# Attention's row maxima in groups of 4, 8 and 16 from a table, with 12 maxima ahead of the loop in place of 28

## The diff under test

The groups come from a table. The first group has 8 quarters, the next six have 4, the next six 8, and the remaining eleven 16: 24 groups in place of 16. The prologue computes 12 maxima, with the transpose of the first group behind 10 of them, and then the scores of quarters 0 to 3 alone. In the loop `issued(q)` quarters of maxima are out after step q: five in every four steps, so that two stand in one step of four, until the look-ahead is 28 at step 63; from there on it is as before. The parts of a group up to quarter 80 are made when its last maximum is out, and transposed two quarters later. A group that isn't four whole heads is put under the queries by three DMAs in place of one. The order of all maxima and transposes in the two pairs of banks comes from a list. A group's parts are split on GpSimd ahead of that step's low half, where they stood behind it. The low halves and the output's part of the loop are unchanged.

```diff
@@ -1569,6 +1569,7 @@
     G = HG
     TC = T // P
     AHEAD, MAXAHEAD = 4, 7
+    FIRST = 12
     RING = 8
     FULL = (3,)
     SIDE = P // 2
@@ -1655,51 +1656,81 @@
             return [(b, h, u) for h in range(NH) for u in range(4)]
 
         LAST = B - 1
-        EARLY = 4 * MAXAHEAD
-        GROUP = 4 * G
-        LATE = 5
-        SPLIT_AT, TURN_AT = 5, GROUP + LATE + GROUP - EARLY
+        QUARTERS = B * NH * 4
+        MaxGroup = namedtuple("MaxGroup", "k b g h0 h1 end lag split")
+        bounds = [0] + list(range(8, 32, 4)) + list(range(32, 80, 8)) + list(range(80, QUARTERS + 1, 4 * G))
+        groups = [MaxGroup(k, m // (4 * NH), m // (4 * G) % G, m // 4 % G, (end - 1) // 4 % G + 1, end,
+                           2 if end <= 80 else 5, 0 if end <= 80 else 2)
+                  for k, (m, end) in enumerate(zip(bounds, bounds[1:]))]
+
+        def issued(q):
+
+            return min(FIRST + 5 * (q + 1) // 4, q + 1 + 4 * MAXAHEAD)
+
+        def maxima_at(q):
+
+            return range(issued(q - 1), min(issued(q), QUARTERS))
+
+        def first_step(n):
+
+            return next(q for q in range(QUARTERS + 1) if issued(q - 1) >= n)
+
+        turns = {x.k: first_step(x.end + x.lag) for x in groups[1:]}
+        splits = {x.k: first_step(x.end + x.split) for x in groups[1:]}
+
+        def turned_at(q):
+
+            return [x for x in groups[1:] if turns[x.k] == q]
+
+        def split_at(q):
+
+            return [x for x in groups[1:] if splits[x.k] == q]
+
+        def maxima_of_prologue():
+
+            return [("max", m) for m in range(groups[0].end + groups[0].lag)] + [("rows", 0)] + [
+                ("max", m) for m in range(groups[0].end + groups[0].lag, FIRST)]
+
+        order = maxima_of_prologue()
+        for q in range(QUARTERS):
+            order += [("rows", x.k) for x in turned_at(q)] + [("max", m) for m in maxima_at(q)]
+        place_of = {item: place for place, item in enumerate(order)}
+
+        def parts_of(x):
+
+            return 1 if x.h1 - x.h0 == G else 3
+
+        def loaded_with(x):
+
+            return 16 * sum(parts_of(y) for y in groups[:x.k + 1] if y.g == x.g)
+
+        def quarter(m):
+
+            return m // (4 * NH), m // 4 % NH, m % 4
+
+        def step_of(b, h, u):
+
+            return (b * NH + h) * 4 + u
 
         def within(b, h):
 
             return not (isinstance(b, int) and b > LAST)
 
...
+        def banks_of(item):
+
+            return psM[:, place_of[item] % 2, :, :]
+
+        def rows_of(x):
+
+            return banks_of(("rows", x.k))[:, 0, 0:P // 2].bitcast(BF16)
+
+        def wait_free(pe, item):
+
+            place = place_of[item]
+            if place < 2:
                 return
...
+            kind, n = order[place - 2]
+            pe.wait_ge(n_copied if kind == "rows" else maxed, n + 1)
 
         with nc.Block() as block:
             @block.sync
@@ -1708,11 +1739,16 @@
                     load_queries(sp, b, g, queries_dram, qst, loaded)
                     load_keys_values(sp, b, g, keys_dram, values_dram, kst, vst, kv_loaded)
 
-                def put_max(b, g):
-
-                    sp.wait_ge(n_copied, b * G + g + 1)
-                    sp.dma_start(qst[KR:AR, g, :, :].rearrange("r h (u s) -> r (h u) s", u=4),
-                                 nrows[:, :]).then_inc(max_loaded[g], 16)
+                def put_max(x):
+
+                    sp.wait_ge(n_copied, x.k + 1)
+                    if parts_of(x) == 1:
+                        sp.dma_start(qst[KR:AR, x.g, :, :].rearrange("r h (u s) -> r (h u) s", u=4),
+                                     nrows[:, :]).then_inc(max_loaded[x.g], 16)
+                        return
+                    for r in range(3):
+                        sp.dma_start(qst[KR + r:KR + r + 1, x.g, x.h0:x.h1, :].rearrange("r h (u s) -> r (h u) s", u=4),
+                                     nrows[(r * G + x.h0) * 4:(r * G + x.h1) * 4, :]).then_inc(max_loaded[x.g], 16)
 
                 def prepare_output(h):
 
@@ -1747,8 +1783,9 @@
                         if b == 1 and h == 6:
                             sp.wait_ge(bo_split, 5)
                             sp.dma_start(o.brows[:, :], bparts[:, :, :]).then_inc(o.brows_loaded, 16)
-                        if h % G == 1 and (due := group_at(b, h - 1, 0, 0)):
-                            put_max(*due)
+                        for q in range(step_of(b, h, 0), step_of(b, h, 4)):
+                            for x in turned_at(q):
+                                put_max(x)
                         sp.wait_ge(copied_out, b * NH + h + 3)
                         for r in range(2):
                             rows = slice(r * SIDE, r * SIDE + HD)
@@ -1760,7 +1797,7 @@
 
                 for i in range(2):
                     sp.sem_inc(stored[i], 64)
-                put_max(0, 0)
+                put_max(groups[0])
                 for b in range(B):
                     batch(b)
                 for i in range(2):
@@ -1775,20 +1812,20 @@
                         nc.gpsimd.tensor_tensor(low[:, low_slot(h, u), :, :], e32[:, slot(h, u), :, :], upper(h, u),
                                                 ALU.subtract).then_inc(lo_pool, 1)
 
-                def max_parts(b, g):
-
...
+                    k, hs = x.k, slice(x.h0, x.h1)
+                    pool.wait_ge(maxed, x.end)
+                    if k > 0:
                         pool.wait_ge(n_xposed, k)
...
+                    m, zeros = nmax[:, x.g % 2, hs, :], nparts[:, 3, hs, :]
+                    nc.gpsimd.tensor_tensor(nparts[:, 0, hs, :], m, zeros, ALU.subtract).then_inc(n1_done, 1)
...
                 nc.gpsimd.memset(nparts[:, :, :, :], 0.0).then_inc(zeros_set, 1)
@@ -1799,16 +1836,16 @@
                 for g in range(G):
                     pool.wait_ge(kv_loaded[g], 16 * KV_LOADS)
                     join_values(nc.gpsimd, 0, g)
-                max_parts(0, 0)
+                max_parts(groups[0])
                 for n in range(AHEAD):
                     halves(*ahead(0, 0, 0, n))
                 def batch(b):
                     for _, h, u in steps(b):
+                        for x in split_at(step_of(b, h, u)):
+                            max_parts(x)
                         b2, h2, u2 = ahead(b, h, u, AHEAD)
                         if within(b2, h2):
                             halves(b2, h2, u2)
-                        if due := group_at(b, h, u, SPLIT_AT):
-                            max_parts(*due)
                 for b in range(B):
                     batch(b)
 
@@ -1821,13 +1858,12 @@
                         act.wait_ge(scored, head * 8 + 2 * u + i + 1)
                         nc.scalar.activation(e32[:, slot(h, u), i, :], psE[:, i, :], ACT.Exp, scale=SC).then_inc(expd, 1)
 
-                def max_copy(b, g):
...
+                    act.wait_ge(n_xposed, x.k + 1)
+                    if x.k > 0:
+                        before = groups[x.k - 1]
+                        act.wait_ge(max_loaded[before.g], loaded_with(before))
+                    nc.scalar.copy(nrows[:, :], rows_of(x)[0:3 * G * 4, :]).then_inc(n_copied, 1)
 
                 def copy_out(b, h):
                     head = b * NH + h
@@ -1837,13 +1873,13 @@
 
                 act.sem_inc(copied_out, 2)
                 act.sem_inc(mixed, RING)
-                max_copy(0, 0)
+                max_copy(groups[0])
                 for n in range(AHEAD):
                     exponentials(*ahead(0, 0, 0, n))
                 def batch(b):
                     for _, h, u in steps(b):
-                        if due := group_at(b, h, u, TURN_AT):
-                            max_copy(*due)
+                        for x in turned_at(step_of(b, h, u)):
+                            max_copy(x)
                         b2, h2, u2 = ahead(b, h, u, AHEAD)
                         if within(b2, h2):
                             exponentials(b2, h2, u2)
@@ -1854,11 +1890,11 @@
 
             @block.vector
             def _(dve):
...
                 nc.vector.memset(psO[:, :, :], 0.0).then_inc(mix_cleared, 1)
-                for m in range(EARLY):
-                    maximum(*ahead(0, 0, 0, m))
-                    if m >= EARLY - AHEAD + 1:
-                        halves(*ahead(0, 0, 0, m - EARLY + AHEAD - 1))
+                for m in range(FIRST):
+                    maximum(m)
                 def batch(b):
                     for _, h, u in steps(b):
                         b2, h2, u2 = ahead(b, h, u, AHEAD - 1)
                         if within(b2, h2):
                             halves(b2, h2, u2)
-                        b2, h2, u2 = ahead(b, h, u, EARLY)
-                        if within(b2, h2):
-                            maximum(b2, h2, u2)
+                        for m in maxima_at(step_of(b, h, u)):
+                            maximum(m)
                         prepare_output(b, h, u)
                         if u == 1:
```

(94 more changed lines are left out.)

## The program it belongs to

```python
Q = query @ Wq.T + bq            # 4 batches, 512 rows, 16 heads of 32
K = key_value @ Wk.T + bk        # 1024 rows of context
V = key_value @ Wv.T + bv
scores = jnp.einsum('bhsd,bhtd->bhst', Q, K) * scale
attn = jax.nn.softmax(scores, axis=-1)
ctx = jnp.einsum('bhst,bhtd->bhsd', attn, V)
```

## Where the time went without the edit

| what | value |
|---|---|
| median of 3 runs | 1614.79 us (1614.68 to 1621.8) |
| profiled execution, its own time | 1620.28 us |
| its span | 1618.6 us |
| busy TensorE / VectorE / ScalarE / GpSimd | 88% / 69% / 59% / 32% |
| mean granted TensorE clock | 0.924 of full |
| attention, first `max_scores` to last `mix` | 702.6 to about 1155 us of the span |
| maxima on VectorE (256) | 309.8 us busy, 1222 ns each |
| low halves on GpSimd (185) | 365.0 us busy |
| exponentials on ScalarE (512) | 277.9 us busy, 595 ns each |

### One profiled run, no edit

The page is one execution under the profiler, slowest core; times in us unless marked ns, Lnnn a source line. Parts: engine busy times, 40 slices in busy tenths (PEclk is TensorE's granted clock), DMA queues, the critical chain, the costliest instruction groups (busy, mean ns, idle before and its releaser), DMA issues. The chain is left out here.

```text
span 1618.6 us, 26820 instructions
## 1 busy us (share of the span) xinstructions
PE 1417.9 (88%) x9991; PEld 852.8 (53%) x9991; DVE 1124.4 (69%) x1457; ACT 949.5 (59%) x1440; POOL 518.7 (32%) x411
## 2 busy tenths in 40 slices
PE   4999997999973984879999999999785999999996
PEld 3555453455542442425776777674232666666653
DVE  4788866568765886667788878875676876556551
ACT  5788752445442873516777777776433866666550
POOL 0122210000030316227999999997510000000000
PEclk7999998999975995968999999999896999999998
DMA  6689761000029339600534435352462966666640
GB/s 234 222 269 297 249 246 59 1 1 1 1 74 354 100 112 205 152 26 14 108 80 90 95 78 106 64 168 55 147 210 92 329 202 229 234 208 205 212 136 24
DMA packets 161652, 230.18 MB, mean 142 GB/s; under 512 B 46173, under 2 KB 79072, under 8 KB 160521
## 3 DMA queue, kind: packets, MB, share of 16 engines
q1 hardware_dynamic: 155704, 202.61, 42.1%
q0 software_dynamic: 5840, 26.14, 4.8%
HBM read 169.62 MB, written 52.59 MB: 137 GB/s over the span
## 5 line engine op out<-in xcount | busy, mean ns | idle before, releaser
L1775 POOL TENSOR_TENSOR t_low<-t_e 128x1024 bf16<-128x1024 f32 x185 | 365.0, 2001 | 49.9 <-ACT t_e L1822 49.9
L1860 DVE TENSOR_REDUCE t_nmax<-t_psM 128x1 f32<-128x1024 f32 x256 | 309.8, 1222 | 75.4 <-PE t_psM L1943 73.5
L1822 ACT ACTIVATE t_e<-t_psE 128x512 f32<-128x512 f32 x512 | 277.9, 595 | 106.1 <-PE t_psE L1965 98.9
L1943 PE MATMUL t_psM<-kst,qst 96*64 96x512 bf16 x1024 | 189.9, 408 | 13.3 <-DVE t_nmax L1860 7.0
L2460 PE MATMUL e_psG<-late_flat,e_w1p 128*128 (+1 forms) x1536 | 172.7, 275 | 16.2 <-DVE e_hT L2404 11.5
L1965 PE MATMUL t_psE<-qst,kst 99*64 99x512 bf16 x1024 | 182.5, 388 | 1.2
L2460 PEld LDWEIGHTS e_psG<-late_flat,e_w1p 128*128 128x128 bf16 x1536 | 151.4, 99 | 37.8 <-DVE e_hT L2404 9.2
L1979 PE MATMUL t_psO<-t_e,vst 128*33 128x512 bf16 x768 | 163.9, 391 | 3.7 <-POOL t_low L1775 3.7
L2475 PE MATMUL e_psO<-e_w2p,e_hT 128*128 128x512 bf16 x768 | 167.1, 379 | 0.0
L1943 PEld LDWEIGHTS t_psM<-kst,qst 96*64 96x64 bf16 x1024 | 89.2, 113 | 77.1 <-DVE t_nmax L1860 35.0
L2475 PEld LDWEIGHTS e_psO<-e_w2p,e_hT 128*128 128x128 bf16 x768 | 75.1, 98 | 89.0
(11 more groups left out here) (281 smaller groups left out, 2374.7 us busy)
## 6 DMA issues: line engine op xcount, KB each, us to landing
piece<-in_L_ffn_w SPq DMA_DIRECT2D x32, 1024.0 KB, 13.9
xres<-in_L_ffn_w SPq DMA_DIRECT2D x32, 1024.0 KB, 14.9
wT<-ternary POOLq DMA_DIRECT2D x8, 1536.0 KB, 24.0
kst<-keys SPq DMA_DIRECT2D x96, 128.0 KB, 3.6
c_rows<-in_ctx SPq DMA_DIRECT2D x8, 1024.0 KB, 10.3
xres<-in_L_ffn_wg SPq DMA_DIRECT2D x8, 1024.0 KB, 7.5
xres<-in_L_ffn_wu SPq DMA_DIRECT2D x8, 1024.0 KB, 7.0
xres<-in_L_ffn_wd SPq DMA_DIRECT2D x8, 1024.0 KB, 6.3
```

Of the source, the lines that this page charges most:

```text
L1775: nc.gpsimd.tensor_tensor(low[:, low_slot(h, u), :, :], e32[:, slot(h, u), :, :], upper(h, u), ALU.subtract).then_inc(lo_pool, 1)
L1822: nc.scalar.activation(e32[:, slot(h, u), i, :], psE[:, i, :], ACT.Exp, scale=SC).then_inc(expd, 1)
L1860: nc.vector.tensor_reduce(nmax[:, h // G % 2, h % G, u:u + 1], banks_of(place_of_max(b, m)).rearrange("p a t -> p (a t)"), AX_X, ALU.max, ...
L1943: last = nc.tensor.matmul(banks_of(place_of_max(b, m))[side * SIDE:(side + 1) * SIDE, i, :], qst[0:KR, g, h % G, s0:s0 + SIDE], kst[0:KR, ...
```

## Timing with the edit

Slower: a run takes 0.74% more time than it did.

The changed kernel takes 1629.32 us (median of 4 runs, 1627.13 to 1631.43) beside 1616.62 us for the kernel before: ratio 1.0074, 95% interval 1.0048 to 1.0100. It is slower: 12.7 us between the two medians, 12 us by the ratio.

The account below looks back on a forecast made before the run. VectorE was taken to bound the prologue, and TensorE, with GpSimd close behind, the loop. The terms -15 + 7.2 + 4.0 + 2 made about -2 us of 1614.79, so 1613 us, range 1607 to 1620.

Parts of the forecast that it names:

- the first mix comes 15 us earlier: Prologue: taking out 16 maxima saves 19.2 us, less 4 us, so the first mix comes about 15 us earlier.
- The 4 us: Prologue: allowance for the first group's chain and the scores of quarters 0 to 3, less hidden by maxima; 4 us lost.
- what the moved work costs TensorE: Loop: 16 quarters of maxima cost 7.2 us, eight more groups' transposes 4.0 us, second group and clock 2 us.
- 2 us for the clock and the first groups: Loop: 2 us added for the second group's parts, due while GpSimd is busy, and a later clock rise.
- from step 64 on nothing changes: Loop from step 64 on: claimed no change, with no term in the sum.
- a transpose costs 0.5 us wherever it stands: Loop: a step with a transpose takes 2.05 us, without 1.55; eight more groups at 0.5 us cost 4.0 us.
- the strongest way to be slower: Loop: VectorE and GpSimd lose slack, 12 early transposes each wait 1 us more; 1625 us; slower by over 0.5%: chance 0.09.
- VectorE has room for five maxima in four steps: Loop: the sum had no VectorE term; only the slower case had VectorE losing its slack.

## Looking back

### Why the prediction was wrong

The forecast was a small gain, 1613 us within 1607 to 1620. The kernel is slower by about 12 us: 1629.32 us beside 1616.62, ratio 1.0074 (1.0048 to 1.0100).

**The main cause.** The change gives 15 us in the prologue and takes 27 us in the loop. Of those, about 13 us are the price of the extra maxima and transposes, and 14 us are three kinds of new waits. The largest is one wait for the DMA that puts the last group's maxima under the queries: its issue fell behind four loads in SyncE's program, and with the issue alone moved ahead of them the end of attention (from step 228 on; 40.65 us before the change) went from 46.55 to 40.78 us, and the kernel took 1623.27 us (ratio 1.0037, 1.0016 to 1.0058). Then come the transposes of the first 64 steps, which wait for GpSimd's parts (four of them moved by a step: 4.5 us less, and together with the issue ahead of the loads the kernel took 1617.82 us, ratio 0.9997, 0.9981 to 1.0012), and VectorE's joins, which add the two halves of the next batch's values (three of them left out: 3.4 us less). With all three edits in one kernel attention is 3.2 us shorter than before the change, and the time is 1615.17 us beside 1619.36 (0.9969, 0.9949 to 0.9988). That kernel leaves work out, the three joins; with the joins in place gain and price of the change cancel, which is the ratio of 0.9997.

**Right: the first mix comes 15 us earlier.** 16 maxima less at 1.20 us each, less 4 us for what they had hidden, made 15; from the first matmul to the first mix the traces have 37.80 and 22.72 us, 15.1 less. The 4 us were an allowance without a row behind it, so that the sum came out so closely is in part luck.

**Right: what the moved work costs TensorE.** 16 quarters of maxima at 0.45 us, eight more transposes at 0.5 us and 2 us for the clock and the first groups made 13.2 us. With the put ahead of the loads, four transposes a step later and three joins left out, steps 0 to 63 took 117.05 us against 103.81, 13.2 us more. Of these 1.9 us are waits that are still there, so the agreement to a tenth is luck; the size is right. A step with two maxima takes 1.97 us where one with one takes 1.53, and the first step takes 2.99 us, since the first mixes now run before the clock has risen (granted 0.50 up to 730 us).

**Wrong: "from step 64 on nothing changes".** The prediction put this term at nothing and gave no reason. For the order of the maxima and transposes on TensorE it holds, and steps 64 to 227 differ by 0.7 us. But the change also rewrote when SyncE issues the put. Before, that was in the second head of each four, a head ahead of the transpose, where SyncE stood waiting for the copy; after, it is in the head whose step holds the transpose, behind the stores of the head before and behind that head's loads. From step 228 to the end attention lost 5.9 us. The wait was 4.7 us at the weight load, and the rest goes with TensorE at half clock after it (granted 0.50 from 1138 to 1144 us). The new place of the put stands in the diff.

**Wrong: a transpose costs 0.5 us wherever it stands.** The price was read from a step of the kernel before, where the parts are asked for four steps ahead of the transpose and nothing waits for them. In the change, parts are asked for one or two steps ahead of their transpose, and GpSimd, busy 44 of 50 us before, begins them after the low half that it is in; TensorE stood 6.5 us in six waits. Waits of the early transposes were named as the strongest way to be slower, 1 us for each of 12, but the sum had only a part of 2 us for the second group's. They were 0 to 1.7 us each, and the three over 1.4 us are at transposes with only one step to the making of their parts. That rival named the right kind of wait and the time of 1625 us was near, but it did not have the put, the largest of the three.

**Wrong: VectorE has room for five maxima in four steps.** The sum had no term for VectorE in the loop. For the reductions there is room (5 x 1.22 us = 6.1 us, in steps that take 6.8). But in those steps VectorE also does three joins of 1.72 us each, which in the kernel before, with gaps of 0.33 us a step, made TensorE wait nowhere. In the kernel with five maxima in four steps they cost 1.1 to 1.2 us each.

The chance of 0.09 for a loss of over 0.5% was too small for a change that cuts the slack of TensorE, VectorE and GpSimd at once.

In the traces a put whose descriptors follow those of other transfers landed late: TensorE took it up 5.5 us after its issue behind four loads, and had no wait at all for it when it was issued 1.85 us earlier and ahead of them. By the Trainium skill, page "DMA: Bandwidth & Descriptors", section "Queues, rings and completion order", each DMA engine takes the descriptors of one ring in order; the 5.5 us behind the loads agree with it.

### What to carry to other kernels

When work is moved from a prologue into a full loop, price it for every engine in the loop, and look for the other things that those engines do there: a share of 76 to 89% has room for the mean, not for a join or a wait that falls at the same time. When a change moves a step to another place, follow it through the program of the engine that issues the DMAs too: a small transfer that work waits for must be issued ahead of bulk loads, and a shift by one step can put it behind them. And a stall in the early loop could be measured to 0.1 us by the start of the same step in two traces, where the times of whole runs vary by several us.

### What the runs showed of the hardware

A tiny operation of GpSimd was held up by VectorE. Its first operation of the parts, 0.20 to 0.22 us in the 23 other groups, took 1.18 us while VectorE did a join from 786.00 to 787.72, and ended 0.05 us behind it:

```profile
786.00 1.72 DVE L1653 TENSOR_TENSOR t_v<-vst 128x1024 f32<-128x1024 bf16 x1
786.59 1.18 POOL L1822 TENSOR_TENSOR t_nparts<-t_nmax,t_nparts 128x8 bf16<-128x8 f32 x1
787.64 1.21 DVE L1896 TENSOR_REDUCE t_nmax<-t_psM 128x1 f32<-128x1024 f32 x1
787.85 0.20 POOL L1824 TENSOR_TENSOR t_nrest<-t_nmax,t_nparts 128x8 f32<-128x8 f32 x1
```

With the three joins left out the same operation took 0.20 us:

```profile
781.15 0.20 POOL L1822 TENSOR_TENSOR t_nparts<-t_nmax,t_nparts 128x8 bf16<-128x8 f32 x1
```

By the Trainium skill, page "SBUF — State Buffer", section "Who interferes with whom", a VectorE instruction with two inputs in SBUF and a GpSimd instruction that reads SBUF want the same port; the trace agrees, with 1.18 us beside 0.20. The transpose behind it stood 1.18 us for its parts, and 0.20 us with the joins left out.

A wait of 4.7 us near the end left TensorE at half clock when it went on: granted 0.50 from 1138 to 1144 us, where the same part of attention without the wait had 1.00. What the wait cost was 5.9 us.
